# The last edge pair of a message-passing layer as one tile of 128 instead of two

### What is the reference?

```python
h = relu(layernorm(x))
# layer 0, over the edges
edge_feat = concat([h[src], h[dst], edge_attr])        # 20000 x 1088
m = mish(mish(edge_feat @ W1 + b1) @ W2 + b2)          # 20000 x 512
agg = segment_sum(m, dst, 1250)
u = mish(concat([h, agg]) @ W3 + b3)
x = x + layernorm(h + u @ W4 + b4) * gamma + beta
# layer 1, over the nodes
h = relu(layernorm(x))
neigh = segment_sum(h[src], dst, 1250) / max(deg, 1)
x = x + layernorm(h @ W_self.T + neigh @ W_neigh.T + bias) * gamma1 + beta1
```

### What was edited?

For the last pair alone the number of tiles is 1 instead of 2 in every engine: half the gathers (GpSimd), half the width of every pass of ScalarE and VectorE, matmuls of 128 columns instead of 256 in z1, which then keeps all of z1 in one bank, one tile instead of two in z2, in the sums and in the adjacency product. Semaphores of a pair are raised by 2 at once where two instructions raised them by 1. So that the last pair is known when the program is built, TensorE's loop over the steps ends one iteration earlier, and that iteration's two steps stand behind it as straight code. The load of the edge features and their split keep the full width.

```diff
+N_LAST = -(-N_EDGES // P) - (ET - 2)
...
+        def tiles_of(p):
+
+            return N_LAST if isinstance(p, int) and p == PAIRS - 1 else 2
...
-                for j in rows:
+                for j in rows[:tiles_of(4 * k + c)]:
                     pool.indirect_dma_start(
...
-                act.activation(r1[:], psum[:, 0:2, :], ACT.Exp).then_inc(s_e1, 1)
+                n = tiles_of(2 * m + c)
+                act.activation(r1[:, 0:n, :], psum[:, 0:n, :], ACT.Exp).then_inc(s_e1, 1)
...
             def cap1(m, c):
                 dve.wait_ge(s_e1, 2 * m + c + 1)
-                dve.tensor_scalar(r1[:], r1[:], EXP_CAP, None, ALU.min).then_inc(s_c1, 1)
+                n = tiles_of(2 * m + c)
+                dve.tensor_scalar(r1[:, 0:n, :], r1[:, 0:n, :], EXP_CAP, None, ALU.min).then_inc(s_c1, 1)
...
-                for b in range(2):
+                n = tiles_of(p)
+                for b in range(n):
                     dve.scalar_tensor_tensor(h1f[:, b, :], r1[:, b, :], 1.0, psum[:, b, :],
-                                             ALU.subtract, ALU.mult).then_inc(s_h1, 1)
+                                             ALU.subtract, ALU.mult).then_inc(s_h1, 2 // n)
...
+                if tiles_of(p) == 1:
+                    dve.tensor_tensor(h1_lo[c % 2][:, :, 0:P], h1f[:, 0, :].rearrange("p (c e) -> p c e", c=C),
+                                      h1_hi[c % 2][:, :, 0:P].bitcast(F32), ALU.subtract).then_inc(s_h1s, 1)
...
                     cols = slice(f * P, (f + 1) * P)
-                    at = (f % 2) * GW
-                    o = psum[:, f // 2, at:at + GW]
-                    pe.matmul(o, w1c_hi[:, cols], ea_st[q][:], start=True, stop=False)
-                    pe.matmul(o, w1c_lo[:, cols], ea_st[q][:], start=False, stop=False)
-                    for j in range(2):
-                        oj = psum[:, f // 2, at + j * P:at + (j + 1) * P]
-                        mm = pe.matmul(oj, ga[q][:, j, cols], ident[:], is_transpose=True, start=False, stop=j == 1)
+                    per_bank = 4 // n
+                    bank, at = f // per_bank, (f % per_bank) * n * P
+                    o = psum[:, bank, at:at + n * P]
+                    pe.matmul(o, w1c_hi[:, cols], ea_st[q][:, 0:n * P], start=True, stop=False)
+                    pe.matmul(o, w1c_lo[:, cols], ea_st[q][:, 0:n * P], start=False, stop=False)
+                    for j in range(n):
+                        oj = psum[:, bank, at + j * P:at + (j + 1) * P]
+                        mm = pe.matmul(oj, ga[q][:, j, cols], ident[:], is_transpose=True, start=False,
+                                       stop=j == n - 1)
                 mm.then_inc(s_pre1, 1)
...
-                for j in range(2):
+                n = tiles_of(p)
+                for j in range(n):
                     o = psum[:, 2 + 2 * q + j, :]
                     for k in range(C):
                         for i, part in enumerate((w_hi, w_lo)):
...
+                    n = tiles_of(p)
                     for f in range(C):
-                        for j in range(2):
+                        for j in range(n):
                             mm = pe.matmul(psum[:, 6, f * W:(f + 1) * W],
                                            r2[q][:, j, f * P:(f + 1) * P],
-                                           onehot[2 * q + j][:, 0:W], start=j == 0, stop=j == 1)
+                                           onehot[2 * q + j][:, 0:W], start=j == 0, stop=j == n - 1)
...
-                with pe.Fori(1, mm) as m:
+                with pe.Fori(1, mm - 1) as m:
                     step(m, 1)
                     step(m, 2)
+                step(mm - 1, 1)
+                step(mm - 1, 2)
                 z2(mm, 1)
```

More of the change, by code:

```diff
@@ L595, in gather_b @@
                 q = c % 2
-                for j in range(2):
+                for j in range(tiles_of(4 * k + c)):
                     pool.wait_ge(s_ga[q][j], 16 * (2 * k + c // 2) + 16)
@@ L738, in e1 @@
                 act.wait_ge(s_pre1, 2 * m + c + 1)
-                act.activation(r1[:], psum[:, 0:2, :], ACT.Exp).then_inc(s_e1, 1)
+                n = tiles_of(2 * m + c)
+                act.activation(r1[:, 0:n, :], psum[:, 0:n, :], ACT.Exp).then_inc(s_e1, 1)
             def sq1(m, c):
                 act.wait_ge(s_c1, 2 * m + c + 1)
-                act.activation(r1[:], r1[:], ACT.Square, bias=1.0).then_inc(s_q1, 1)
+                n = tiles_of(2 * m + c)
+                act.activation(r1[:, 0:n, :], r1[:, 0:n, :], ACT.Square, bias=1.0).then_inc(s_q1, 1)
@@ L745, in ln1 @@
             def ln1(m, c):
                 act.wait_ge(s_q1, 2 * m + c + 1)
-                act.activation(r1[:], r1[:], ACT.Ln, bias=1.0).then_inc(s_l1, 1)
+                n = tiles_of(2 * m + c)
+                act.activation(r1[:, 0:n, :], r1[:, 0:n, :], ACT.Ln, bias=1.0).then_inc(s_l1, 1)
             def x1q(m, c):
                 act.wait_ge(s_l1, 2 * m + c + 1)
-                act.activation(r1[:], r1[:], ACT.Exp, bias=LN2, scale=-1.0).then_inc(s_x1, 1)
+                n = tiles_of(2 * m + c)
@@ L753, in e2 @@
+                act.activation(r1[:, 0:n, :], r1[:, 0:n, :], ACT.Exp, bias=LN2, scale=-1.0).then_inc(s_x1, 1)
             def e2(m, c):
                 act.wait_ge(s_zb, 2 * m + c + 1)
-                act.activation(r2[c % 2][:], zb[c % 2][:], ACT.Exp, scale=-1.0).then_inc(s_e2, 1)
+                n = tiles_of(2 * m + c)
+                act.activation(r2[c % 2][:, 0:n, :], zb[c % 2][:, 0:n, :], ACT.Exp, scale=-1.0).then_inc(s_e2, 1)
             def sq2(m, c):
                 act.wait_ge(s_c2, 2 * m + c + 1)
-                act.activation(r2[c % 2][:], r2[c % 2][:], ACT.Square, bias=1.0).then_inc(s_q2, 1)
+                n = tiles_of(2 * m + c)
@@ L763, in ln2 @@
+                act.activation(r2[c % 2][:, 0:n, :], r2[c % 2][:, 0:n, :], ACT.Square, bias=1.0).then_inc(s_q2, 1)
             def ln2(m, c):
                 act.wait_ge(s_q2, 2 * m + c + 1)
-                act.activation(r2[c % 2][:], r2[c % 2][:], ACT.Ln, bias=1.0).then_inc(s_l2, 1)
+                n = tiles_of(2 * m + c)
+                act.activation(r2[c % 2][:, 0:n, :], r2[c % 2][:, 0:n, :], ACT.Ln, bias=1.0).then_inc(s_l2, 1)
             def x2q(m, c):
                 act.wait_ge(s_l2, 2 * m + c + 1)
-                act.activation(r2[c % 2][:], r2[c % 2][:], ACT.Exp, bias=LN2, scale=-1.0).then_inc(s_x2, 1)
+                n = tiles_of(2 * m + c)
@@ L771, in step @@
+                act.activation(r2[c % 2][:, 0:n, :], r2[c % 2][:, 0:n, :], ACT.Exp, bias=LN2, scale=-1.0).then_inc(s_x2, 1)
             def step(m, c, first=True, second=True):
@@ L1023, in cap1 @@
                 dve.wait_ge(s_e1, 2 * m + c + 1)
-                dve.tensor_scalar(r1[:], r1[:], EXP_CAP, None, ALU.min).then_inc(s_c1, 1)
+                n = tiles_of(2 * m + c)
+                dve.tensor_scalar(r1[:, 0:n, :], r1[:, 0:n, :], EXP_CAP, None, ALU.min).then_inc(s_c1, 1)
             def cap2(m, c):
                 dve.wait_ge(s_e2, 2 * m + c + 1)
-                dve.tensor_scalar(r2[c % 2][:], r2[c % 2][:], EXP_CAP, None, ALU.min).then_inc(s_c2, 1)
+                r = r2[c % 2][:, 0:tiles_of(2 * m + c), :]
+                dve.tensor_scalar(r, r, EXP_CAP, None, ALU.min).then_inc(s_c2, 1)
             def tail1(m, c):
@@ L1047, in h1_high @@
                     dve.wait_ge(s_pre2, 2 * p - 2)
-                dve.tensor_copy(h1_hi[c % 2][:].rearrange("p c e -> p (c e)"),
-                                h1f[:].rearrange("p a b -> p (a b)")).then_inc(s_h1hi, 1)
+                if tiles_of(p) == 1:
+                    dve.tensor_copy(h1_hi[c % 2][:, :, 0:P], h1f[:, 0, :].rearrange("p (c e) -> p c e", c=C)
+                                    ).then_inc(s_h1hi, 1)
+                else:
+                    dve.tensor_copy(h1_hi[c % 2][:].rearrange("p c e -> p (c e)"),
+                                    h1f[:].rearrange("p a b -> p (a b)")).then_inc(s_h1hi, 1)
             def h1_low(m, c):
@@ L1054, in h1_low @@
                 dve.wait_ge(s_h1hi, p + 1)
[L1055 to L1058, removed]
+                if tiles_of(p) == 1:
+                    dve.tensor_tensor(h1_lo[c % 2][:, :, 0:P], h1f[:, 0, :].rearrange("p (c e) -> p c e", c=C),
+                                      h1_hi[c % 2][:, :, 0:P].bitcast(F32), ALU.subtract).then_inc(s_h1s, 1)
+                else:
+                    dve.tensor_tensor(h1_lo[c % 2][:].rearrange("p c e -> p (c e)"),
+                                      h1f[:].rearrange("p a b -> p (a b)"),
+                                      h1_hi[c % 2][:].rearrange("p c e -> p (c e)").bitcast(F32),
+                                      ALU.subtract).then_inc(s_h1s, 1)
             def z2_bias(m, c):
@@ L1063, in z2_bias @@
                 dve.wait_ge(s_pre2, 2 * (2 * m + c) + 2)
-                dve.tensor_tensor(zb[q][:], psum[:, 2 + 2 * q:4 + 2 * q, :], b2b[:], ALU.subtract).then_inc(s_zb, 1)
+                n = tiles_of(2 * m + c)
```

(25 more changed lines are left out.)

### What did one profiled run look like?

The page is one execution under the profiler, slowest core; times in us unless marked ns, Lnnn a source line. Parts: engine busy times, 40 slices in busy tenths (PEclk is TensorE's granted clock), DMA queues, the critical chain, the costliest instruction groups (busy, mean ns, idle before and its releaser), DMA issues. The chain is left out here.

```text
span 1051.3 us, 19157 instructions
## 1 busy us (share of the span) xinstructions
PE 1019.9 (97%) x6042; PEld 891.0 (85%) x6042; DVE 901.2 (86%) x1648; ACT 740.3 (70%) x820; POOL 515.6 (49%) x396
## 2 busy tenths in 40 slices
PE   6899899999999999999999999999999999999997
PEld 5679788888888888888888888888888888887885
DVE  6634999999999999999999999999999987776365
ACT  1412688888888888888888888888888884453221
POOL 0304866666666666666666666666666320111010
PEclk9999999999999999999999999999999999999999
DMA  8674566566666656666566566666566594863364
GB/s 282 175 246 117 131 140 132 131 134 130 135 136 129 134 129 136 131 131 133 127 139 129 127 132 136 133 129 134 129 139 143 142 194 107 152 125 64 55 180 127
DMA packets 87455, 146.00 MB, mean 139 GB/s; under 512 B 25522, under 2 KB 36482, under 8 KB 87426
## 3 DMA queue, kind: packets, MB, share of 16 engines
q0 software_dynamic: 39712, 95.90, 44.8%
q1 hardware_dynamic: 47714, 49.72, 16.9%
HBM read 129.92 MB, written 15.66 MB: 138 GB/s over the span
## 5 line engine op out<-in xcount | busy, mean ns | idle before, releaser
L599 POOL DMA_INDIRECT ga<-tab_b,idx_ab x158 | 263.7, 1669 | 156.9 <-DMA ga<-tab_a,idx_ab 129.8
L588 POOL DMA_INDIRECT ga<-tab_a,idx_ab x158 | 203.0, 1285 | 123.8 <-PE psum L1578 77.5
L1595 PE MATMUL psum<-w_hi,h_hi 128*128 128x512 f32 x632 | 254.5, 403 | 1.4 <-DVE h_hi L1048 1.3
L1595 PE MATMUL psum<-w_lo,h_hi 128*128 128x512 f32 x632 | 247.9, 392 | 0.0
L1616 PEld LDWEIGHTS psum<-onehot,r 128*128 128x128 f32 x1264 | 153.8, 192 | 7.4 <-issue 1.4
L1600 PE MATMUL psum<-w_hi,h_lo 128*128 128x512 f32 x632 | 156.5, 390 | 0.1
L1616 PE MATMUL psum<-onehot,r 128*128 128x48 f32 x1264 | 149.3, 272 | 1.3 <-DVE aggT L1102 1.3
L739 ACT ACTIVATE r<-psum 128x1024 f32<-128x1024 f32 x79 | 81.2, 1028 | 97.0 <-PE psum L1578 97.0
L1595 PEld LDWEIGHTS psum<-w_hi,h_hi 128*128 128x128 f32 x632 | 118.9, 188 | 25.1 <-DVE h_hi L1048 1.7
L1600 PEld LDWEIGHTS psum<-w_hi,h_lo 128*128 128x128 f32 x632 | 118.4, 188 | 25.5 <-DVE h_lo L1055 0.9
L1595 PEld LDWEIGHTS psum<-w_lo,h_hi 128*128 128x128 f32 x632 | 119.1, 188 | 23.3
(11 more groups left out here) (141 smaller groups left out, 1996.8 us busy)
## 6 DMA issues: line engine op xcount, KB each, us to landing
ea_raw<-ea_t SPq DMA_DIRECT2D x158, 64.0 KB
adj_d<-adjT SPq DMA_DIRECT2D x10, 320.0 KB, 5.4
adj_in<-adj_d SPq DMA_DIRECT2D x10, 320.0 KB, 3.9
xin<-x SPq DMA_DIRECT2D x10, 256.0 KB, 4.2
tab_h<-hout SPq DMA_DIRECT2D x10, 256.0 KB, 4.9
tab_a<-a_sb SPq DMA_DIRECT2D x10, 256.0 KB, 5.2
tab_b<-b_sb SPq DMA_DIRECT2D x10, 256.0 KB, 4.7
ht<-v_b SPq DMA_DIRECT2D x10, 256.0 KB, 7.8
```

Source lines behind the costliest of these rows:

```text
L588: pool.indirect_dma_start(out=ga[q][:, j, :], out_offset=None, in_=tab_a, in_offset=bass.IndirectOffsetOnAxis(ap=idx_ab[c // 2 % 2][:, q, ...
L599: pool.indirect_dma_start(out=ga[q][:, j, 0:D], out_offset=None, in_=tab_b, in_offset=bass.IndirectOffsetOnAxis(ap=idx_ab[c // 2 % 2][:, q ...
L1595: pe.matmul(o, h1_hi[q][:, k, j * P:(j + 1) * P], part[slot][:, k, :], start=k + i == 0, stop=False)
```

### How fast was the old version?

| | |
|---|---|
| time before, median of 3 runs | 1055.56 us (1052.78 to 1056.67) |
| profiled execution, its own time | 1053.13 us |
| its span | 1051.3 us |
| mean granted TensorE clock | 0.994 |
| TensorE matmul busy | 1019.9 us (97%), 6042 instructions |
| VectorE busy | 901.2 us (86%) |
| ScalarE busy | 740.3 us (70%) |
| GpSimd busy | 515.6 us (49%) |
| z1 of the last pair | 838.19 to 840.04 us, four groups of a high, a low and two transposing matmuls, 0.42 us from group to group |
| z2 of the last pair | from 847.55 us, 24 matmuls, 0.23 us from one to the next |
| ScalarE on 128x1024 (one of the eight passes) | 1.06 us |
| VectorE on 128x1024: cap, cast, subtract or bias | 0.69, 0.69, 1.22 us |
| VectorE, the two products at the end of a mish | 2 x 0.64 us |

### What did the forecast say?

TensorE bounds the kernel up to 853 us, then takes turns with VectorE and ScalarE. The W4 product starts 5.9 us earlier, less about 1 us for the clock; net gain 4.6: 1051.0 us, 8 in 10 between 1048.2 and 1054.0.

### What happened to the run time?

The edit saved 0.55% of the run time.

The kernel took 1048.95 us (median of 10 runs, 1046.15 to 1051.42) against 1054.29 us (1051.48 to 1060.18, 10 runs) before. The ratio, which is that of the means, is 0.9945, with a 95% interval of 0.9925 to 0.9966: 5.8 us less, between 3.6 and 7.9 (the medians differ by 5.3). The forecast was 4.6 us less. The interval holds both, and it reaches over the border at 0.5%: the forecast had put 0.41 on a gain above it and 0.53 on a change within it.

What follows compares the result with a forecast made beforehand.

Steps and rivals of the forecast that it cites:

- TensorE's padding work: On TensorE in the last pair: 4.7 us less, from z1 0.9, adjacency product 0.2, z2 2.7 and half of 1.88 of sums.
- ScalarE's and VectorE's padding work: In the last pair: ScalarE loses half of eight passes of 1.06 us, 4.2 us, and VectorE some 4 to 5 us.
- The places on the chain: Starts behind the last pair: first W3 product 3.2 us earlier, second some 5.5 us earlier, W4 product 5.9 us earlier.
- The 1 us taken off for the clock: Half-clock stretch may move into the first W3 product or the W4 product, where nothing hides it: about 1 us lost.
- The way to the other side: Gaps ahead of the first W3 and W4 products both end in half clock, about 4.5 us more each: about 1059 us.

### Why the forecast held, and which of its terms did not

In this part z1, z2 and the sums are TensorE's three kinds of products for a pair of edge tiles; the sums over the destinations of the last pair are "the last sums". The first and second W3 product are those of node groups 0 and 1, the W4 product is that of group 0. VectorE splits an operand into a high and a low part before TensorE can use it; g_lo and u_lo are the low parts that the first W3 product and the W4 product need. All distances are counted from the start of the last pair's z1.

**The main cause.** For 30 us behind the start of the last pair's z1, TensorE on one side and ScalarE and VectorE on the other hand work to each other, and the two sides are nearly even. The padding tile was on both. Taken off both, it brings the node stages forward by 3.9 us at an equal clock. Taken off TensorE alone it brought 0.8 us and off ScalarE and VectorE alone 1.5, both read from traces of kernels with the idle time filled so that the clock hardly mattered. The rest of the gain, about 2.5 us counted in this order, is the clock. Before the change TensorE sat idle for 1.28 us ahead of the last sums, the granted clock then fell to 0.50 (1.2 GHz), and the second W3 product behind it took 8.15 us. After the change the idle time is 0.64 us, the clock stayed at 1.00 and the product took 5.83 us. With unread matmuls in that idle time and all the padding kept, an instruction well behind it (the first low split of y in the second node group) came 2.5 us earlier. That makes 6.4 us at that point of the traces, and 5.6 at the end of the adjacency products; the timed runs gave 5.8 (3.6 to 7.9). Counted the other way round the clock's share is smaller. An estimate: the fall before the change was 6.8 us at half clock (1.6 of the 2.52 us of the last sums, whose granted clock was 0.69, and 5.27 of the product), which is 3.4 us of lost work, and after the change the wait of 1.69 us ahead of the W4 product would hide half of it. So 1.7 to 2.5 us are the clock, and the rest is padding work that left both sides.

**TensorE's padding work, put at 4.7 us (0.9 of z1, 0.2 adjacency, 2.7 of z2, half of 1.88 of sums).** It was about 4.4. z1 was mis-sized. It went from 1.85 to 1.33 us, so 0.5 instead of 0.9: a group of its matmuls went from 0.46 us (not the 0.42 that the forecast used, half of which would be 0.8 for four groups) to 0.31 at half the columns and with one transpose fewer. The Trainium skill, "TensorE: Matmul & The Clock Gate", section "Back-to-back issue gap", says that the spacing in a stream of weight loads and matmuls is set by both of them. The trace agrees, since three of the four weight loads of a group stayed and it took two thirds of its time, not half. The adjacency product gave 0.3 us (2.05 to 1.74 from the sums ahead of it to z1). z2's 2.7 and the half of the sums were right: twelve matmuls of 0.23 us fewer, and 0.89 us for eight sums against 1.70 for sixteen, start to start.

**ScalarE's and VectorE's padding work, put at 4.2 and 4 to 5 us.** A pass of ScalarE on 128x512 took 0.63 us, where half of 1.06 is 0.53, so eight of them gave 3.4 us. VectorE's cast went from 0.69 to 0.43, its split from 1.22 to 0.69, and its busy time in all fell by 3.2 us. Too much was put down for both engines by taking half of durations that don't halve with the width.

**The places on the chain.** The first W3 product was to start 3.2 us earlier, held by VectorE's g_lo; it did so by 3.05, with a wait of 0.38 us for g_lo. The second was to be 5.5 us earlier and was 5.3. That term was right in part by luck: 3.2 us, half of the idle time of 1.28 and half of 1.88 add up to 4.8 only. What made up the 5.3 is that the last sums had taken 2.52 us in place of 1.70 before the change, since the clock fell within them; so 0.8 us of it is the clock, which the forecast meant to count apart. The W4 product was to be 5.9 us earlier behind a wait of up to 2 us for u_lo; it was 5.8, with a wait of 1.69. The handovers held although each engine's saving was put too high, because most of that saving doesn't lie on the chain at any one time. Two handovers were not in the forecast: VectorE's low part of z2's operand held TensorE in the last pair's z2 before the change (ready at 13.33 us, used at 13.38) and after it (10.64 and 10.70), and with TensorE's padding alone gone this was a wait of 1.94 us. And VectorE's addition behind the second W3 product waited 2.05 us for it before the change and not at all after.

**The 1 us taken off for the clock.** This step failed, in its sign. The forecast had the half-clock stretch move to a place where nothing hides it. It was gone in the profiled execution. The idle time ahead of it had been halved and the last sums with it; that the fall came from the idle time is borne out by the kernel before with this time filled, where it was gone too. The clock gave 1.7 to 2.5 us where it was to cost 1. The time alone can't show this, since its interval of 3.6 to 7.9 us also holds the 4.6 forecast. (5.9 less 1 is 4.9; the forecast's 4.6 takes off 1.3.) The mean granted clock says the same for more than one execution: 0.9937 over 35 executions of the kernel before, 0.9961 over 10 after, 0.9965 over 10 of the kernel before with its idle time filled.

**The way to the other side (new gaps that end in half clock).** It is real, but not in this kernel: with the padding taken off TensorE alone the new wait was 1.94 us, the clock fell to 0.50 for 7 us, and the first W3 product began later than with all the padding. In the whole change VectorE follows, the new gap is 0.38 us, and no fall came, nor did one behind the wait of 1.69 us ahead of the W4 product. The Trainium skill, in the same page's section "A second HAM failure mode: psum-queue depth-cycling", tells of a kernel in which frequent short idle times between groups of matmuls made the clock swing between its two levels. These traces agree in that short idle times can be enough, with falls behind 1.28, 1.94 and even 0.64 us; here each fall came behind a single one.

**What stays open.** Whether an idle time brings the fall is not settled by its length: 0.64 us did in the kernel with ScalarE and VectorE alone on one tile and not in the whole change, and 2.2 us ahead of a set of transposes in the node stage did in five of the eight profiled executions. So the 2.5 us are what the clock was worth in the executions profiled, and not a constant.

### What carries over to other kernels?

Where two engines hand work back and forth and are nearly even, work that is padding on both has to go from both: here each side alone gave 0.8 and 1.5 us, both together 3.9. Price the tail by a walk through the handovers, with durations at the new width and not half of the old, and look at what idle time goes or comes: an idle time of one or two microseconds ahead of a long product can cost more in clock than in waiting (1.28 us of idle here stood ahead of a fall that took 2.5). Compare two executions from the last common event ahead of the change, since here the start of the last pair alone drifted by 6 us from kernel to kernel.

### What did the runs show of the hardware?

With unread matmuls in an idle time of 1.28 us the granted clock stayed at 1.00, and the product behind it took 5.8 us instead of 8.15. Taking work off TensorE alone made a later product start 0.3 us later (17.36 against 17.06 us), through a wait of 1.94 us and the half clock behind it. A fall lasted 3 to 7 us, and 4 in place of 7 us with every engine's work unchanged. In the node stage a fall in five of eight executions cost 1.6 us each (18.97 instead of 17.36 us from the low splits of y of group 2 to those of group 3). At half the width a ScalarE pass took 0.63 us in place of 1.06, and VectorE's split 0.69 in place of 1.22.
